# Part products of the last seven-product pair in another order, the weight's low part on GpSimd, and later residual additions

## The chip, the cores and the metric

The kernel runs on the 8 cores of one Trainium2 chip. Every core runs the same program on its own 512 rows of the adjacency matrix. The time is the device time of the slowest core, in microseconds, taken as the median over runs.

Engine names: PE is TensorE (PEld its weight loads), DVE is VectorE, ACT is ScalarE, POOL is GpSimd, SP is SyncE, which issues the DMAs here.

## The reference

```
support = x @ weight                     # [4096, 512] @ [512, 512]
output  = adj @ support + bias           # [4096, 4096] @ [4096, 512]
x       = layernorm(x + output)          # per row, eps 1e-5, no gain and no offset
```

All of it is fp32. The kernel computes `(adj @ x) @ weight` instead of `adj @ (x @ weight)`: the aggregate `adj @ x` of one core is 512 x 512, and the second product is small.

## The kernel before

**Precision.** A TensorE operand is split into a high part (the value written as fp32r) and a low part (value minus high part). Each product becomes three matmuls: high by high, low by high, high by low (`products`, lines 526 to 530). ACT makes the high parts, DVE the low ones (`low`, line 391: a subtraction that reads the value and the high part from SBUF).

**First stage, the aggregate.** The 4096 nodes come in 20 pieces (`PIECES`, `KINDS`). Pieces 0 to 7 hold one block of 128 nodes, pieces 8 to 19 hold two. Of the latter, seven are of kind "W": their two blocks are multiplied in the manner of Strassen, with seven part products of half size in place of eight. DVE forms the sums for these (`make_sums`). Four of the part products go to `agg` directly, or to a quarter of it. The other ones, numbered 0 to 3, are collected over all seven W pieces in the four banks of `acc` (`part_products`). The last W piece is piece 18 (`LAST_SEVEN`); piece 19, of the plain kind "S", follows it and closes `agg`, feature block by feature block (`agg_complete`, line 593).

**The join.** After the last W piece the four collected products have to be combined and added to `agg`. ACT copies product 0 to `joined` (line 345). DVE then makes four quarters from it (lines 457, 460, 462, 466), each with one operand in SBUF and one in PSUM. In the kernel before, `joined` is the space of `w_raw`, so that the join can only begin when the weight's parts are done. Then, for five parts of the aggregate (`AGG_PARTS`: three whole feature blocks and two halves of the last), DVE adds `agg` (line 474), ACT writes the high part (line 349) and DVE the low part (line 479).

**Second stage.** PE multiplies the aggregate's parts by the weight's (lines 596 to 639) in five groups, `finish`: three row tiles of 512 columns, then the left and the right half of the last tile. The right half has its residual added by PE itself, through an identity matrix (lines 612 to 615), from `residual_hi` (ACT, line 353) and `residual_lo` (DVE, line 482, a subtraction with two SBUF operands).

**The weight.** It is centred along its rows first: ACT copies it with a row sum (line 326), DVE makes `w_shift` from the sum (line 437), ACT writes `w_hi` (line 331) and DVE `w_lo` (line 447).

**Residual and layer norm.** POOL adds the bias to the four row tiles of `residual` (line 289, four additions of 128 x 512 that read two SBUF operands). DVE adds residual and `row_shift` to each finished group (line 491, `y`), ACT squares and sums it (line 368), DVE makes the variance (line 497), POOL its power -0.5 (line 294), and ACT (line 374, tiles 0 and 1, and line 384) or DVE (lines 511 and 519) scale. SP stores a tile when it is scaled.

**Order.** Every engine runs its instructions in the order written, and waits stand in that order too: on ACT the squares and the scaling of all groups are one queue behind `residual_hi`; on DVE the additions of `y` and the variances are one queue behind `residual_lo`.

Of the kernel before, what the change touches and what calls it, by code (L numbers as in the profile page):

```python
# [79 lines left out]

HOMES = homes()
IDLE = next(q for q in range(PART_QUARTERS - SUMS + 1)
            if q + SUMS <= HOMES[LAST_PIECE][0] or HOMES[LAST_PIECE][0] + COLUMNS["S"] <= q)

# [6 lines left out]
def build_program():  # L91
# [18 lines left out]
    with ExitStack() as ctx:  # L110
# [37 lines left out]
        normal = sums[:, 1].rearrange("p (t h) c -> p t (h c)", h=2)  # L148
        joined = w_raw
        part_products = acc[:].rearrange("p m (f c) -> p m f c", f=2)  # L150
# [23 lines left out]
        sums_lo_ready = sem("sums_lo_ready")  # L174
        part_products_complete = sem("part_products_complete")
        first_product_copied = sem("first_product_copied")
# [3 lines left out]
        lower_right_ready = sem("lower_right_ready")  # L180
        joined_added = sem("joined_added")
        w_hi_ready = sem("w_hi_ready")
        w_lo_ready = sem("w_lo_ready")
# [97 lines left out]
        @block.gpsimd  # L281
        def _(pool):

            pool.wait_ge(w_lo_ready, FBLOCKS)
            pool.wait_ge(row_sum_ready, TILES)
            pool.wait_ge(bias_landed, DMA)
            pool.wait_ge(rows_landed, DMA)
            for t in range(TILES):
                nc.gpsimd.tensor_tensor(residual[:, t], residual[:, t], bias_all[:], ALU.add).then_inc(residual_ready, 1)  # L289

            pool.wait_ge(exponent_ready, 1)
            for t in range(TILES):
                pool.wait_ge(variance_ready, t + 1)
                nc.gpsimd.tensor_tensor(rstd[:, t], variance[:, t], exponent[:], ALU.pow).then_inc(rstd_ready, 1)

        @block.scalar
        def _(act):
# [32 lines left out]
            for f in range(FBLOCKS):  # L330
                nc.scalar.activation(w_hi[:, f], w_raw[:, f], ACT.Identity,
                                     bias=w_shift[:, f:f + 1]).then_inc(w_hi_ready, 1)
            act.wait_ge(bias_landed, DMA)
# [8 lines left out]

            act.wait_ge(w_lo_ready, FBLOCKS)
            act.wait_ge(part_products_complete, 1)
            nc.scalar.activation(joined[:, 0:2, 0:HALF], part_products[:, 0], ACT.Copy).then_inc(first_product_copied, 1)

            for n, (f, rows) in enumerate(AGG_PARTS):
                act.wait_ge(joined_added, n + 1)
                nc.scalar.activation(agg_hi[:, f, rows], joined[:, f, rows], ACT.Copy).then_inc(agg_hi_ready, 1)  # L349

            act.wait_ge(residual_ready, TILES)
            act.wait_ge(row_shift_ready, 1)
# [35 lines left out]
        def _(dve):  # L388
# [25 lines left out]
            for i, kind in enumerate(KINDS):  # L414
# [7 lines left out]
                else:  # L422
# [6 lines left out]
                    if i < LAST_PIECE and KINDS[i + 1] == "W":  # L429
                        make_sums(i + 1)  # L430
                    if kind == "W":
# [3 lines left out]
                if i == WEIGHT_SUMMED:  # L435
                    dve.wait_ge(w_sum_ready, FBLOCKS)
                    nc.vector.tensor_scalar(w_shift[:], w_sum[:], -1.0 / FEATURES, 0.0, ALU.mult,
                                            ALU.add).then_inc(w_shift_ready, 1)

# [3 lines left out]

            dve.wait_ge(w_shift_ready, 1)
            for f in range(FBLOCKS):
                dve.wait_ge(w_hi_ready, f + 1)
                low_of_shifted(w_lo[:, f], w_raw[:, f], w_shift[:, f:f + 1], w_hi[:, f]).then_inc(w_lo_ready, 1)
            dve.wait_ge(row_sum_ready, TILES)
            dve.wait_ge(bias_sum_ready, 1)
            nc.vector.tensor_scalar(row_shift[:], row_sum[:], bias_sum[:], -1.0 / FEATURES, ALU.add,  # L450
                                    ALU.mult).then_inc(row_shift_ready, 1)
# [3 lines left out]
            dve.wait_ge(part_products_complete, 1)  # L455
            dve.wait_ge(first_product_copied, 1)
            nc.vector.tensor_tensor(lower[:, :, right_half], upper[:, :, left_half], part_products[:, 2],
                                    ALU.add).then_inc(base_ready, 1)
            dve.wait_ge(base_ready, 1)
            nc.vector.tensor_tensor(upper[:, :, right_half], lower[:, :, right_half], part_products[:, 1],  # L460
                                    ALU.subtract).then_inc(upper_right_ready, 1)
            nc.vector.tensor_tensor(lower[:, :, left_half], lower[:, :, right_half], part_products[:, 3],
                                    ALU.subtract).then_inc(lower_left_ready, 1)
            dve.wait_ge(upper_right_ready, 1)
            dve.wait_ge(lower_left_ready, 1)
            nc.vector.tensor_tensor(lower[:, :, right_half], lower[:, :, left_half], part_products[:, 1],
# [3 lines left out]
            for n in range(len(AGG_PARTS) + 1):  # L470
# [5 lines left out]
                if n > 0:  # L476
                    f, rows = AGG_PARTS[n - 1]
                    dve.wait_ge(agg_hi_ready, n)
                    low(agg_lo[:, f, rows], joined[:, f, rows], agg_hi[:, f, rows]).then_inc(agg_lo_ready, 1)

            dve.wait_ge(residual_hi_ready, 1)
# [41 lines left out]
        def _(pe):  # L523
# [45 lines left out]
            for i, kind in list(enumerate(KINDS))[OPENING:LAST_PIECE]:  # L569

                pe.wait_ge(lo_ready, i - OPENING + 1)
                if kind == "W":
                    w = SEVENTHS.index(i)
                    opens, closes = w == 0, i == LAST_SEVEN
                    part_product(part_products[:, 0], i, 0, 1, opens, closes)
                    part_product(agg_quarters[:, 0:2, 0], i, 2, 3, False, False)
                    pe.wait_ge(sums_lo_ready, w + 1)
                    part_product(part_products[:, 3], i, 6, 9, opens, closes)
                    part_product(part_products[:, 1], i, 8, 7, opens, closes)
                    last = part_product(part_products[:, 2], i, 10, 11, opens, closes)  # L580
                    if closes:
                        last.then_inc(part_products_complete, 1)
                    part_product(agg_quarters[:, 0:2, 1], i, 12, 5, False, False)
# [86 lines left out]
```

## Time and profile before

| what | us |
|---|---|
| median of 3 runs | 109.54 (109.41 to 109.92) |
| the profiled execution, its time | 109.42 |
| its span on the slowest core (core 7) | 107.9 |
| spans of the eight cores | 107.0 to 107.9 |
| PE busy, of the span | 100.3 (93%) |
| DVE busy | 83.2 (77%) |
| ACT busy | 57.5 (53%) |
| POOL busy | 7.4 (7%) |

The profile is of core 7. The time of an execution is 1.5 us more than this core's span. Matmul records overlap, since the matmuls are pipelined, so that PE's load is read from the starts of its rows and not from their lengths. A row that merges several instructions says how many (x4).

### The profile page before, as it was taken

The page shows a single profiled execution, that of the slowest core. Times are in us where ns is not written, and L with a number is a line of the kernel's source. Part 1 is how long each engine was busy: PE and PEld are TensorE (multiplying, and loading weights), DVE is VectorE, ACT ScalarE, POOL GpSimd, SP SyncE. Part 2 cuts the span into 40 slices and gives each one's busy share as a digit, 9 for nine tenths or more (in the row PEclk, how much of TensorE's full clock was granted, in tenths as well). Part 3 has the DMA queues.
Part 4 walks back from the last instruction along what each step waited for, and adds up shares of the span by engine and source line. Part 5 has one row for each costly group of instructions (what it writes and reads, how often), then busy time and mean ns, then how long its engine had stood idle before and what let it go on. Part 6 is the DMA issues. An engine that isn't in the chain of part 4 may idle for free.

```text
span 107.9 us, 1717 instructions; the slowest of 8 cores (107.0 to 107.9 us)
## 1 busy us (share of the span) xinstructions
PE 100.3 (93%) x592; PEld 87.9 (81%) x592; DVE 83.2 (77%) x103; ACT 57.5 (53%) x72; POOL 7.4 (7%) x12
## 2 busy tenths in 40 slices
PE   5895999999999999999999999999999999999920
PEld 4664888888888998889999889999999987688910
DVE  0327944919989999999999999999999389853440
ACT  5222273375299309694138743988469804634530
POOL 0000000000000000000000000000000395003130
PEclk9999999999999999999999999999999999999996
DMA  1989999999999999999999950000000000000252
GB/s 34 227 245 333 317 290 342 358 346 298 349 346 358 343 328 334 288 336 315 346 304 280 332 92 0 0 0 0 6 0 0 0 0 0 0 3 0 103 194 97
DMA packets 5384, 20.36 MB, mean 189 GB/s; under 512 B 512, under 2 KB 640, under 8 KB 3840
## 3 DMA queue, kind: packets, MB, share of 16 engines
q1 hardware_dynamic: 5376, 20.25, 58.7%
q8 instruction: 5, 0.08, 0.3%
q14 instruction: 3, 0.02, 0.1%
HBM read 19.20 MB, written 1.05 MB: 188 GB/s over the span
## 4 chain that ended last, share of the span: by engine, by line
PE 79%; DMA 6%; DVE 5%; ACT 3%; issue 2%; SPq 1%; POOLq 1%; DVEq 0%; ACTq 0%
PE agg L528 14%; PE agg L529 14%; PE agg L530 14%; PE acc L530 6%; PE acc L529 6%; PE acc L528 6%; DMA raw<-operands 6%; PE acc L605 3%; PE agg L559 3%; PE acc L600 3%; PE acc L599 3%; PE agg L562 3%; PE agg L565 3%; ACT hi L349 1%; DVE w_raw L474 1%
## 5 line engine op out<-in xcount | busy, mean ns | idle before, releaser
L393 DVE TENSOR_TENSOR lo<-raw,hi 128x512 fp32r<-128x512 f32 (+3 forms) x24 | 33.7, 1420 | 5.5 <-ACT hi L322 5.5
L528 PE MATMUL agg<-hi 128*128 128x512 f32 (+1 forms) x98 | 33.7, 344 | 0.0
L529 PE MATMUL agg<-lo,hi 128*128 128x512 f32 (+1 forms) x98 | 33.7, 344 | 0.0
L530 PE MATMUL agg<-hi,lo 128*128 128x512 f32 (+1 forms) x98 | 33.7, 344 | 0.0
L314 ACT ACTIVATE hi<-sums 128x2048 fp32r<-128x2048 f32 x7 | 13.4, 1920 | 17.4 <-DVE sums L411 17.4
L530 PEld LDWEIGHTS agg<-hi,lo 128*128 128x128 f32 x98 | 18.6, 190 | 2.2
L528 PEld LDWEIGHTS agg<-hi 128*128 128x128 f32 x98 | 18.6, 190 | 2.1
L529 PEld LDWEIGHTS agg<-lo,hi 128*128 128x128 f32 x98 | 18.6, 190 | 2.1
L322 ACT ACTIVATE hi<-raw 128x2048 fp32r<-128x2048 f32 (+1 forms) x9 | 13.7, 1530 | 6.1 <-DMA raw<-operands 6.1
L393 DVE TENSOR_TENSOR lo<-sums,hi 128x2048 fp32r<-128x2048 f32 x7 | 16.0, 2286 | 0.4 <-ACT hi L314 0.4
L530 PE MATMUL acc<-hi,lo 128*128 128x256 f32 x56 | 15.8, 283 | 0.0
L529 PE MATMUL acc<-lo,hi 128*128 128x256 f32 x56 | 15.8, 283 | 0.0
L528 PE MATMUL acc<-hi 128*128 128x256 f32 x56 | 15.8, 283 | 0.0
L320 ACT ACTIVATE hi<-raw 128x1536 fp32r<-128x1536 f32 x7 | 10.3, 1478 | 2.7 <-PE agg L530 1.6
L289 POOL TENSOR_TENSOR residual<-residual,bias_all 128x512 f32<-128x512 f32 x4 | 5.1, 1301 | 84.7 <-ACT sums L338 84.7
L529 PEld LDWEIGHTS acc<-lo,hi 128*128 128x128 f32 x56 | 10.7, 192 | 0.1
L528 PEld LDWEIGHTS acc<-hi 128*128 128x128 f32 x56 | 10.7, 192 | 0.1
L530 PEld LDWEIGHTS acc<-hi,lo 128*128 128x128 f32 x56 | 10.7, 192 | 0.0
L417 DVE CAST hi<-raw 128x512 fp32r<-128x512 f32 x4 | 1.7, 426 | 5.9 <-DMA raw<-operands 5.9
L605 PE MATMUL acc<-w_hi,lo 128*128 128x512 f32 (+1 forms) x16 | 5.8, 371 | 0.2 <-DVE lo L393 0.2
L599 PE MATMUL acc<-w_hi,hi 128*128 128x512 f32 (+1 forms) x16 | 5.9, 368 | 0.0
L559 PE MATMUL agg<-hi 128*128 128x512 f32 x16 | 4.5, 401 | 1.5 <-DVE hi L417 1.5
(68 smaller groups left out, 107.9 us busy)
## 6 DMA issues: line engine op xcount, KB each, us to landing
raw<-operands SPq DMA_DIRECT2D x12, 1024.0 KB, 10.8
raw<-operands SPq DMA_DIRECT2D x8, 256.0 KB, 6.3
raw<-operands SPq DMA_DIRECT2D x4, 512.0 KB, 10.5
w_raw<-weight SPq DMA_DIRECT2D x1, 1024.0 KB, 12.6
residual<-x_rows SPq DMA_DIRECT2D x1, 1024.0 KB, 10.8
out<-sums SPq DMA_DIRECT2D x4, 256.0 KB, 2.1
bias_all<-bias SPq DMA_DIRECT2D x1, 256.0 KB, 7.5
eye_raw<-identity SPq DMA_DIRECT2D x1, 64.0 KB, 10.6
```

Of the source, the lines that this page charges most:

```text
L289: nc.gpsimd.tensor_tensor(residual[:, t], residual[:, t], bias_all[:], ALU.add).then_inc(residual_ready, 1)
L314: nc.scalar.activation(quarters(hi, i - 1, 6, 14), sums[:, w % 2], ACT.Copy).then_inc(sums_hi_ready, 1)
L320: nc.scalar.activation(quarters(hi, i, 0, 6), raw_quarters(i, 1, 7), ACT.Copy).then_inc(hi_ready, 1)
L322: nc.scalar.activation(quarters(hi, i, 0, COLUMNS[kind]), raw_piece(i), ACT.Copy).then_inc(hi_ready, 1)
L393: return nc.vector.tensor_tensor(destination, source, high.bitcast(FP32), ALU.subtract)
L528: nc.tensor.matmul(target, left_hi, right_hi, start=start, stop=False)
L529: nc.tensor.matmul(target, left_hi, right_lo, start=False, stop=False)
L530: return nc.tensor.matmul(target, left_lo, right_hi, start=False, stop=stop)
L559: nc.tensor.matmul(agg[:, f], cut(hi, i, 0, f), part(hi, i, 2, 4), start=i == 0, stop=False)
L562: nc.tensor.matmul(agg[:, f], cut(lo, i, 0, f), part(hi, i, 2, 4), start=False, stop=False)
L599: nc.tensor.matmul(target, agg_hi[:, f, cuts[t]], w_hi[:, f, columns], start=f == 0 and j != right, stop=False)
L605: return nc.tensor.matmul(target, agg_lo[:, f, cuts[t]], w_hi[:, f, columns], start=False, stop=f == FBLOCKS - 1)
```

## The change

- **Order of the last W piece on PE.** Product 0 comes first, as before; then products 2, 3 and 1, each with a semaphore of its own, and the three products that go to `agg` come last. Before, one of the latter stood second, and one semaphore told of all four.
- **`joined` gets a space of its own**, the raw operands of piece 17, which are no longer needed then. So ACT's copy of product 0 no longer waits for the weight; it stands ahead of the bias and row sums in ACT's queue. DVE's four quarters follow the products' own semaphores.
- **The weight's parts.** `w_shift` is made one instruction earlier on DVE. ACT shifts the weight in place (four instructions) and makes `w_hi` by one more copy of 128 x 2048. The low part is a plain subtraction, and POOL does it (four of 128 x 512), after DVE's last subtraction of the first stage.
- **The residual additions on POOL** wait for the aggregate's last low part (`agg_lo_ready`, all five), and run in the order of tiles 0, 3, 1, 2. `residual_hi` waits for the first two of them, and the `y` of a tile for its own.
- **`row_shift`** moves on DVE behind the aggregate's low parts.

On ACT before, between the weight's high part and the squares of tile 0 (`hi` in the L349 rows is the aggregate's high part):

```order
L331 ACTIVATE w_hi<-w_raw,w_shift 128x512 [waits w_shift_ready]
L331 ACTIVATE w_hi<-w_raw,w_shift 128x512 x3
L334 ACTIVATE sums,bias_sum<-bias_all 128x512 [waits bias_landed]
L338 ACTIVATE sums,row_sum<-residual 128x512 [waits rows_landed,bias_sum_ready]
L338 ACTIVATE sums,row_sum<-residual 128x512 x3
L341 ACTIVATE eye<-eye_raw 128x128 [waits eye_landed]
L345 ACTIVATE w_raw<-acc 128x2x256 [waits w_lo_ready,part_products_complete]
L349 ACTIVATE hi<-w_raw 128x512 [waits joined_added] x3
L349 ACTIVATE hi<-w_raw 128x256 [waits joined_added] x2
L353 ACTIVATE residual_hi<-residual,row_shift 128x256 [waits residual_ready,row_shift_ready]
L368 ACTIVATE sums,squares<-sums 128x512 [waits y_ready,row_sum_ready]
```

and the same place of ACT after (`raw<-acc` is the copy of product 0, L362 the aggregate's high part):

```order
L341 ACTIVATE w_raw<-w_raw,w_shift 128x512 [waits w_shift_ready]
L341 ACTIVATE w_raw<-w_raw,w_shift 128x512 x3
L344 ACTIVATE w_hi<-w_raw 128x2048 [waits w_shifted]
L347 ACTIVATE raw<-acc 128x2x256 [waits lo_ready,first_product_complete]
L351 ACTIVATE sums,bias_sum<-bias_all 128x512 [waits sums_lo_ready,bias_landed]
L355 ACTIVATE sums,row_sum<-residual 128x512 [waits rows_landed,bias_sum_ready]
L355 ACTIVATE sums,row_sum<-residual 128x512 x3
L358 ACTIVATE eye<-eye_raw 128x128 [waits eye_landed]
L362 ACTIVATE hi<-raw 128x512 [waits joined_added] x3
L362 ACTIVATE hi<-raw 128x256 [waits joined_added] x2
L366 ACTIVATE residual_hi<-residual,row_shift 128x256 [waits residual_ready,row_shift_ready]
L381 ACTIVATE sums,squares<-sums 128x512 [waits y_ready]
```

The copy of product 0 moved ahead of the bias and row sums, and a copy for `w_hi` came in; `residual_hi` kept its place ahead of the squares.

On POOL before, all that stands in its queue ahead of the powers:

```order
L281 UNCONDITIONAL_BRANCH [waits barrier_Pool_Activation_PE_DVE_SP_gather]
L289 TENSOR_TENSOR residual<-residual,bias_all 128x512 [waits w_lo_ready,row_sum_ready,bias_landed,rows_landed]
L289 TENSOR_TENSOR residual<-residual,bias_all 128x512 x3
L294 TENSOR_TENSOR rstd<-variance,exponent 128x1 [waits exponent_ready,variance_ready]
L294 TENSOR_TENSOR rstd<-variance,exponent 128x1 [waits variance_ready] x3
```

and after:

```order
L292 TENSOR_TENSOR w_lo<-w_raw,w_hi 128x512 [waits lo_ready,w_hi_ready]
L292 TENSOR_TENSOR w_lo<-w_raw,w_hi 128x512 x3
L299 TENSOR_TENSOR residual<-residual,bias_all 128x512 [waits agg_lo_ready,row_sum_ready,bias_landed,rows_landed]
L299 TENSOR_TENSOR residual<-residual,bias_all 128x512 x3
L304 TENSOR_TENSOR rstd<-variance,exponent 128x1 [waits exponent_ready,variance_ready]
L304 TENSOR_TENSOR rstd<-variance,exponent 128x1 [waits variance_ready] x3
```

Four subtractions came in, and the four residual additions now wait for the aggregate's low parts in place of the weight's.

On DVE after, from the aggregate's last low parts to the second tile's `y` (before, the same rows stood there without `row_shift`, L489, which was made ahead of the join):

```order
L406 TENSOR_TENSOR lo<-raw,hi 128x256 [waits agg_hi_ready] x2
L489 TENSOR_SCALAR row_shift<-row_sum,bias_sum 128x4 [waits row_sum_ready,bias_sum_ready]
L455 SCALAR_TENSOR_TENSOR residual_lo<-residual,row_shift,residual_hi 128x256 [waits residual_hi_ready]
L502 SCALAR_TENSOR_TENSOR sums<-acc,row_shift,residual 128x512 [waits residual_ready,row_shift_ready,acc_complete]
L508 TENSOR_SCALAR variance<-squares 128x1 [waits squares_ready]
L502 SCALAR_TENSOR_TENSOR sums<-acc,row_shift,residual 128x512 [waits residual_ready,row_shift_ready,acc_complete]
```

`residual_lo` still stands ahead of the first `y`, and `row_shift` came in ahead of it.

The core of the diff:

```diff
-        joined = w_raw
+        joined = raw[:, JOINED:JOINED + SUMS].rearrange("p (f h) c -> p f (h c)", h=2)
...
         def _(pool):
-            pool.wait_ge(w_lo_ready, FBLOCKS)
+            pool.wait_ge(lo_ready, LAST_PIECE - OPENING + 1)
+            pool.wait_ge(w_hi_ready, 1)
+            for f in range(FBLOCKS):
+                nc.gpsimd.tensor_tensor(w_lo[:, f], w_raw[:, f], w_hi[:, f].bitcast(FP32), ALU.subtract).then_inc(w_lo_ready, 1)
+
+            pool.wait_ge(agg_lo_ready, len(AGG_PARTS))
             pool.wait_ge(row_sum_ready, TILES)
...
-            for t in range(TILES):
+            for t in (0, LAST, 1, 2):
                 nc.gpsimd.tensor_tensor(residual[:, t], residual[:, t], bias_all[:], ALU.add).then_inc(residual_ready, 1)
...
-            act.wait_ge(residual_ready, TILES)
+            act.wait_ge(residual_ready, 2)
             act.wait_ge(row_shift_ready, 1)
...
-                dve.wait_ge(residual_ready, t + 1)
+                dve.wait_ge(residual_ready, (1, 3, 4, 2)[t])
...
+                    if i == LAST_SEVEN:
+                        part_product(part_products[:, 0], i, 0, 1, opens, True).then_inc(first_product_complete, 1)
+                        pe.wait_ge(sums_lo_ready, w + 1)
+                        part_product(part_products[:, 2], i, 10, 11, opens, True).then_inc(third_product_complete, 1)
+                        part_product(part_products[:, 3], i, 6, 9, opens, True).then_inc(fourth_product_complete, 1)
+                        part_product(part_products[:, 1], i, 8, 7, opens, True).then_inc(second_product_complete, 1)
+                        part_product(agg_quarters[:, 0:2, 0], i, 2, 3, False, False)
```

## Rows read from the trace of the kernel before

**Rows 1.** Stretches: us; busy us (count) of PE, PEld, DVE, ACT, POOL; clock; DMA

```profile
91.00:94.50 3.50, 3.26 (x14) 2.24 (x14) 3.22 (x8) 1.84 (x4) 0.00 (x0) 1.00 0.00 0
94.50:103.20 8.70, 8.69 (x51) 7.50 (x49) 4.05 (x11) 3.83 (x11) 1.64 (x3) 1.00 0.09 33
```

**Rows 2.** Chain of work that ended last, 84 to 93.3: start, us, what

```profile
85.31 0.49 ACT w_raw L345
...
88.08 0.70 DVE w_raw L466
...
90.32 0.64 ACT hi L349
...
92.50 0.70 PE acc L605 x2
```

**Rows 3.** Timeline of PE: start, us, engine, line, operation, out<-in, shapes

```profile
80.48 0.28 PE L528 MATMUL acc<-hi 128*128 128x256 f32 x1
...
85.52 0.40 PE L528 MATMUL agg<-hi 128*128 128x512 f32 x1
...
90.76 0.39 PE L530 MATMUL agg<-hi,lo 128*128 128x512 f32 x1
...
94.43 0.40 PE L599 MATMUL acc<-w_hi,hi 128*128 128x512 f32 x1
```

**Rows 4.** Timeline of DVE and ACT, 76 to 82; brackets: idle before, releaser

```profile
76.81 2.29 DVE L393 TENSOR_TENSOR lo<-sums,hi 128x2048 fp32r<-128x2048 f32 x1
...
79.09 2.29 DVE L393 TENSOR_TENSOR lo<-raw,hi 128x2048 fp32r<-128x2048 f32 x1
79.27 2.57 ACT L331 ACTIVATE w_hi<-w_raw,w_shift 128x512 fp32r<-128x512 f32 x4 [2.43 <-DVE w_shift L437]
```

**Rows 5.** Timeline of POOL's additions and DVE's last operations on the aggregate

```profile
85.38 5.06 POOL L289 TENSOR_TENSOR residual<-residual,bias_all 128x512 f32<-128x512 f32 x4 [84.69 <-ACT sums L338]
...
90.46 0.69 DVE L393 TENSOR_TENSOR lo<-w_raw,hi 128x512 fp32r<-128x512 f32 x1 [0.23 <-ACT hi L349]
...
92.27 0.42 DVE L474 TENSOR_TENSOR w_raw<-agg,w_raw 128x256 f32<-128x256 f32 x1
...
94.23 0.42 DVE L393 TENSOR_TENSOR lo<-w_raw,hi 128x256 fp32r<-128x256 f32 x1 [0.28 <-ACT hi L349]
```

**Rows 6.** Timeline of ACT and DVE, residual parts to the last variance

```profile
94.04 0.49 ACT L353 ACTIVATE residual_hi<-residual,row_shift 128x256 fp32r<-128x256 f32 x1
...
94.63 0.48 DVE L442 SCALAR_TENSOR_TENSOR residual_lo<-residual,row_shift,residual_hi 128x256 fp32r<-128x256 f32 x1
...
95.25 0.75 DVE L491 SCALAR_TENSOR_TENSOR sums<-acc,row_shift,residual 128x512 f32<-128x512 f32 x1
...
96.15 0.63 ACT L368 ACTIVATE sums<-sums 128x512 f32<-128x512 f32 x1 [1.62 <-DVE sums L491]
...
96.98 0.15 DVE L497 TENSOR_SCALAR variance<-squares 128x1 f32<-128x1 f32 x1 [0.98 <-ACT sums L368]
...
100.18 0.75 DVE L491 SCALAR_TENSOR_TENSOR sums<-acc,row_shift,residual 128x512 f32<-128x512 f32 x1 [0.90 <-PE acc L605]
...
101.03 0.63 ACT L368 ACTIVATE sums<-sums 128x512 f32<-128x512 f32 x1 [1.38 <-DVE sums L491]
...
101.66 0.71 ACT L374 ACTIVATE sums<-sums,rstd 128x512 f32<-128x512 f32 x1
...
102.27 0.40 ACT L368 ACTIVATE sums<-sums 128x256 f32<-128x256 f32 x1
...
102.87 0.15 DVE L508 TENSOR_SCALAR left_variance<-squares 128x1 f32<-128x1 f32 x1 [0.71 <-ACT sums L368]
...
102.98 0.49 DVE L511 TENSOR_SCALAR sums<-sums,rstd 128x512 f32<-128x512 f32 x1
...
103.28 0.38 ACT L368 ACTIVATE sums<-agg 128x256 f32<-128x256 f32 x1 [0.52 <-PE agg L605]
...
103.86 0.21 DVE L516 TENSOR_SCALAR variance<-squares,left_variance 128x1 f32<-128x1 f32 x1 [0.40 <-ACT sums L368]
```

More of the change, by code:

```diff
@@ L81 @@
 HOMES = homes()
+JOINED = PIECES[LAST_PIECE - 2][0] % RAW_BLOCKS * BLOCK_QUARTERS
 IDLE = next(q for q in range(PART_QUARTERS - SUMS + 1)
@@ L174, in build_program @@
         sums_lo_ready = sem("sums_lo_ready")
-        part_products_complete = sem("part_products_complete")
+        first_product_complete = sem("first_product_complete")
+        second_product_complete = sem("second_product_complete")
+        third_product_complete = sem("third_product_complete")
+        fourth_product_complete = sem("fourth_product_complete")
         first_product_copied = sem("first_product_copied")
@@ L181, in build_program @@
         joined_added = sem("joined_added")
+        w_shifted = sem("w_shifted")
         w_hi_ready = sem("w_hi_ready")
@@ L330, in _ @@
             for f in range(FBLOCKS):
-                nc.scalar.activation(w_hi[:, f], w_raw[:, f], ACT.Identity,
-                                     bias=w_shift[:, f:f + 1]).then_inc(w_hi_ready, 1)
+                nc.scalar.activation(w_raw[:, f], w_raw[:, f], ACT.Identity,
+                                     bias=w_shift[:, f:f + 1]).then_inc(w_shifted, 1)
+            act.wait_ge(w_shifted, FBLOCKS)
+            nc.scalar.activation(w_hi[:], w_raw[:], ACT.Copy).then_inc(w_hi_ready, 1)
+            act.wait_ge(lo_ready, LAST_PIECE - 2 - OPENING + 1)
+            act.wait_ge(first_product_complete, 1)
+            nc.scalar.activation(joined[:, 0:2, 0:HALF], part_products[:, 0], ACT.Copy).then_inc(first_product_copied, 1)
+            act.wait_ge(sums_lo_ready, len(SEVENTHS))
             act.wait_ge(bias_landed, DMA)
@@ L341, in _ @@
             nc.scalar.activation(eye[:], eye_raw[:], ACT.Copy).then_inc(eye_ready, 1)
-            act.wait_ge(w_lo_ready, FBLOCKS)
-            act.wait_ge(part_products_complete, 1)
-            nc.scalar.activation(joined[:, 0:2, 0:HALF], part_products[:, 0], ACT.Copy).then_inc(first_product_copied, 1)
             for n, (f, rows) in enumerate(AGG_PARTS):
@@ L430, in _ @@
                         make_sums(i + 1)
+                    if i == WEIGHT_SUMMED:
+                        dve.wait_ge(w_sum_ready, FBLOCKS)
+                        nc.vector.tensor_scalar(w_shift[:], w_sum[:], -1.0 / FEATURES, 0.0, ALU.mult,
+                                                ALU.add).then_inc(w_shift_ready, 1)
                     if kind == "W":
@@ L434, in _ @@
                         low(quarters(lo, i, 6, 14), sums[:, w % 2], quarters(hi, i, 6, 14)).then_inc(sums_lo_ready, 1)
[L435 to L438, printed above, removed]
             def low_of_shifted(destination, source, shifting, high):
                 return nc.vector.scalar_tensor_tensor(destination, source, shifting, high.bitcast(FP32), ALU.add, ALU.subtract)
[L444 to L451, printed above, removed]
             upper, lower = joined[:, 0:2], joined[:, 2:4]
             left_half, right_half = slice(0, HALF), slice(HALF, FEATURES)
-            dve.wait_ge(part_products_complete, 1)
             dve.wait_ge(first_product_copied, 1)
+            dve.wait_ge(third_product_complete, 1)
             nc.vector.tensor_tensor(lower[:, :, right_half], upper[:, :, left_half], part_products[:, 2],
@@ L459, in _ @@
             dve.wait_ge(base_ready, 1)
+            dve.wait_ge(fourth_product_complete, 1)
+            nc.vector.tensor_tensor(lower[:, :, left_half], lower[:, :, right_half], part_products[:, 3],
+                                    ALU.subtract).then_inc(lower_left_ready, 1)
+            dve.wait_ge(second_product_complete, 1)
             nc.vector.tensor_tensor(upper[:, :, right_half], lower[:, :, right_half], part_products[:, 1],
                                     ALU.subtract).then_inc(upper_right_ready, 1)
-            nc.vector.tensor_tensor(lower[:, :, left_half], lower[:, :, right_half], part_products[:, 3],
-                                    ALU.subtract).then_inc(lower_left_ready, 1)
+            dve.wait_ge(lower_left_ready, 1)
             dve.wait_ge(upper_right_ready, 1)
-            dve.wait_ge(lower_left_ready, 1)
             nc.vector.tensor_tensor(lower[:, :, right_half], lower[:, :, left_half], part_products[:, 1],
@@ L479, in _ @@
                     low(agg_lo[:, f, rows], joined[:, f, rows], agg_hi[:, f, rows]).then_inc(agg_lo_ready, 1)
+            dve.wait_ge(row_sum_ready, TILES)
+            dve.wait_ge(bias_sum_ready, 1)
+            nc.vector.tensor_scalar(row_shift[:], row_sum[:], bias_sum[:], -1.0 / FEATURES, ALU.add,
+                                    ALU.mult).then_inc(row_shift_ready, 1)
             dve.wait_ge(residual_hi_ready, 1)
@@ L573, in _ @@
                     w = SEVENTHS.index(i)
[L574 to L582, printed above, removed]
+                    opens = w == 0
+                    if i == LAST_SEVEN:
[5 more added lines that the diff above has]
+                        part_product(agg_quarters[:, 0:2, 0], i, 2, 3, False, False)
+                    else:
+                        part_product(part_products[:, 0], i, 0, 1, opens, False)
+                        part_product(agg_quarters[:, 0:2, 0], i, 2, 3, False, False)
+                        pe.wait_ge(sums_lo_ready, w + 1)
+                        part_product(part_products[:, 3], i, 6, 9, opens, False)
+                        part_product(part_products[:, 1], i, 8, 7, opens, False)
+                        part_product(part_products[:, 2], i, 10, 11, opens, False)
                     part_product(agg_quarters[:, 0:2, 1], i, 12, 5, False, False)
```

## The prediction

> **What bounds the kernel now.** I first read the busy time by stretch. PE is at work in nearly every stretch at a granted clock of 1.00 (2.4 GHz); of the 3.50 us from 91.0 it is busy for 3.26, of the 8.70 that follow for 8.69 [rows 1]. So the kernel is bound by PE, but for the opening, this one hole and the 4.7 us behind PE's last matmul. Then I read the chain of waits around the hole. It leaves PE: ACT copies product 0 at 85.31, DVE's four quarters follow up to 88.08, ACT makes high parts up to 90.96, DVE a low part, and PE goes on at 92.50 [rows 2]. The timeline of PE sizes the hole. The last piece's 24 matmuls of 512 columns start from 85.52 to 90.76, at 23 pitches of 0.228, so it ends at 90.99. The twelve matmuls of the first group need 2.73 and could be over at 93.72; the second group starts at 94.43 [rows 3]. The hole is worth **0.71 us**, and that is all that a join made sooner can give.
>
> Last I read the tail: on ACT and DVE the residual parts, `y`, squares, variances, up to the last variance at 103.86 [rows 6]. The last squares (103.28) were released by PE: before, this chain keeps up with PE. Who sets the end after the change is the question.
>
> **The join.** The collected products of the last W piece begin at 80.48 [rows 3]. The chain shows product 0 copied only at 85.31 [rows 2], since the weight's parts and the sums of bias and rows are ahead of it in ACT's queue. After the change: `w_shift` takes the place in front of DVE's subtraction at 76.81 and is done at about 76.97, no longer behind it, near 79.2. ACT, idle since 76.84 (2.43 ahead of 79.27), shifts the weight in 2.57 to about 79.7 [rows 4]; the one copy of 128 x 2048 takes no longer than DVE's subtraction of that size, 2.29, so it ends by 82.0. The copy of product 0 (0.5) ends near 82.5. Six matmuls of 256 columns make a product: 42 lie between 80.48 and 85.52, so 0.72 each [rows 3]. The four are complete near 81.4, 82.1, 82.8 and 83.5. DVE's last subtraction still ends at 81.4 (79.09 and 2.29) [rows 4]. From ACT's copy to the end of the four quarters it took 85.31 to 88.78 before, 3.5 us [rows 2]; so, from a copy that starts at 82.0, they end at about 85.5. The first feature block of `agg` is complete at about 87.1 (a quarter of 85.52 to 90.99, and 0.2 of pipeline). The join thus has over 1 us to spare, and the additions to `agg` follow PE's own pace. PE finds its operands and the hole closes: −0.71 on PE, whose last matmul ends at about 102.5.
>
> POOL's four subtractions for `w_lo` are of the shape of its residual additions, 5.06 for four [rows 5]. From 82.0 they last to 87.1; PE wants them at 91.0. Cover: four microseconds. DVE's 2.7 us for `w_lo` are taken off an engine that is not the bound there: nothing. The order of PE's products moves no work: nothing. Beside POOL's subtractions DVE runs only the quarters, with one operand in PSUM, as beside the additions before.
>
> **The residual.** This is where the time goes. POOL's additions started at 85.38 and were over at 90.44, under the join [rows 5]. Now they wait for the aggregate's last low part. That was done at 94.65 (94.23 and 0.42). Its five operations from the first half of the last block took 2.38 from 92.27 [rows 5]; they now start when PE's last matmul has landed (90.76, 0.39 long, and 0.10 of hand-over), so at 91.25, and end at 93.63. With 0.25 for four waits in POOL's queue (an estimate: 0.14 passes with three, from 95.11 to 95.25 on DVE [rows 6]), POOL starts at 93.88. Two additions, 2.53, are over at 96.41. Only then may ACT make `residual_hi`, and both ACT's squares and DVE's `y` are queued behind that. By the spacings of [rows 6]:
>
> - `residual_hi` 96.55; `residual_lo` 0.59 behind, 97.14; `y` of tile 0 another 0.62, 97.76, where it was 95.25.
> - Squares of tile 0 (0.90 behind) 98.66; variance (0.83) 99.49; `y` of tile 1 with 0.25 for the variance and three waits 99.74.
> - Squares 100.59 (0.85, as from 100.18 to 101.03); variance 101.42; `y` of tile 2 101.67; its squares 102.52.
> - Scaling of tile 1 103.15 (0.63); squares of the left half 103.76 (0.61); squares of the right half 104.2 (the left one's 0.40 and a little). PE had been done since 102.5, so PE's gain is not seen.
> - DVE: the left variance 104.36 (0.60 behind its squares), scaling of tile 2 104.47 (0.11), 0.49 long, and the last variance at **104.9**, where it was 103.86.
>
> What follows (power, scaling, store) is as before. PE's own wait for `residual_lo` falls at 100.6 and costs nothing. POOL's powers are queued behind its additions, which end at 98.9, ahead of the first variance. `row_shift` lies in DVE's idle time. So without any collision the chain ends 1.0 us later.
>
> One cost no row shows: `residual_lo` reads two SBUF operands on DVE while POOL adds, reading two as well. Before, POOL's additions lay beside DVE operations with one SBUF operand; the next with two started at 90.46, 0.02 behind POOL's end at 90.44 [rows 5]. DVE asks at 97.14. The third addition then runs to 97.68, the fourth to 98.94. The cost is bounded by 0 (beside the quarters, with one SBUF operand, the four additions kept an even 5.06 and a quarter its 0.70 [rows 2, 5]) and by 1.80 (wait for all of POOL's queue). A gain is excluded, as nothing is taken off that path. The rows nearest in shape say 0 but lack just the second operand, so I take a value between: the end of the addition that runs, **0.54**.
>
> The Trainium skill's page "SBUF — State Buffer", section "Who interferes with whom", says that a DVE instruction with two SBUF inputs contends with a GpSimd instruction that reads SBUF, and that the pair of ports is held for a whole instruction. No run here shows it yet. By that rule the sum is 110.96 or, if POOL keeps the ports to its last addition, 112.2; without it, 110.4. It speaks against this change.
>
> **Sum.** Against the profiled execution: 109.42 + 1.0 + 0.54 = 110.96. The median of the runs is 0.12 above that execution, so **111.1 us**.
>
> **The rivals.**
>
> - *No collision.* DVE's `residual_lo` runs beside the addition unhindered: 109.54 + 1.0 = **110.5**. For it speaks the even pace beside one-operand operations; against it, that every two-operand operation of DVE lay outside POOL's additions [rows 5].
> - *POOL first.* The four additions are queued back to back (5.06 for four, no gap [rows 5]), and DVE comes in only behind the last: 1.80 in place of 0.54, **112.3**. For it speaks that lack of a gap; against it, that DVE asks before the fourth begins.
> - *Faster.* POOL's additions run quicker when DVE stands still. DVE ran the quarters beside them before [rows 2, 5], and is idle now. Two additions precede `residual_hi`. To lose nothing they would have to shrink from 2.53 by 1.0, to 0.77 each; at 0.40 each (1.7 sooner) PE sets the end again, at 109.54 − 0.71 = **108.8**. Against it: DVE's operations in that stretch took one SBUF operand and were not stretched either, so there is no sign that either side paid.
> - *No difference.* The tail's spacings are partly waits, which shrink if several instructions are late together (the 0.25 twice, 0.49 of the scaling ahead of the last variance): some 0.5 less, and no collision: **110.0**.
>
> That the join is not made sooner would leave the hole open on PE, and the low parts up to 1.0 us later; it would make things worse, so it is no case of its own.
>
> **How the numbers follow.** Forecast (collision with one addition) 0.42; no collision 0.27; POOL first 0.16; no difference 0.09; faster 0.06. All of the first three are over 110.1, the bound of 0.5%, about what a measurement of this kernel can tell from no change. So faster 0.06, same 0.09, slower 0.85. The range reaches from 109.9, the lower end of no collision (its chain could be 0.5 too long), to 112.4, the end of POOL first; what is left out is faster and the rest of the errors.
>
> **What would show it.** Right: PE without a hole between 91 and 94; POOL's additions beginning near 93.9; `y` of tile 0 at 97.8 to 98.4 in place of 95.25; the last squares released by ACT's own queue, not by PE; the chain of waits through POOL's residual addition. The collision: a gap on DVE, or a longer `residual_lo`, that ends with POOL's third addition. Wrong: `y` of tile 0 before 96, a last variance that still follows PE, or a hole on PE behind the last piece.

## The result and the profile after

The changed kernel takes **111.27 us** (median of 5 runs, 111.10 to 111.39); the one before took 109.54 on the same chip. The ratio is 1.0153, its 95% interval 1.0122 to 1.0183. Below, a run's mean span is the mean over its eight cores; ratios and mean spans leave out executions in which one die was disturbed.

The profiled execution took 111.39; its slowest core is core 0, span 109.8, where rows of before are of core 7. The last W piece begins at 81.01 instead of 80.48, so 0.53 is added to every predicted position; in the mean of the eight cores it begins at 80.28 and began at 80.21, so this shift belongs to these two cores and not to the change. First the busy time of the stretches that answer to [rows 1], with their columns:

```profile
91.50:95.00 3.50, 3.50 (x17) 2.90 (x16) 2.47 (x7) 1.18 (x3) 0.49 (x1) 1.00 0.00 0
95.00:103.70 8.70, 7.95 (x48) 6.92 (x46) 3.45 (x7) 2.70 (x7) 5.81 (x6) 1.00 0.01 3
```

PE's 0.24 of idle time in the first stretch is gone, at the same granted clock of 1.00, and PE is done before the second ends. The timeline of all engines shows how; it answers to [rows 3 to 6] (columns as in [rows 3], in brackets the idle time before and its releaser):

```profile
78.34 2.57 ACT L341 ACTIVATE w_raw<-w_raw,w_shift 128x512 f32<-128x512 f32 x4 [0.23 <-DVE w_shift L446]
81.00 1.92 ACT L344 ACTIVATE w_hi<-w_raw 128x2048 fp32r<-128x2048 f32 x1
81.01 0.28 PE L539 MATMUL acc<-hi 128*128 128x256 f32 x1
...
82.82 0.57 ACT L347 ACTIVATE raw<-acc 128x512 f32<-128x512 f32 x1
83.06 5.05 POOL L292 TENSOR_TENSOR w_lo<-w_raw,w_hi 128x512 fp32r<-128x512 f32 x4 [82.37 <-ACT w_hi L344]
...
85.82 0.69 DVE L472 TENSOR_TENSOR raw<-raw,acc 128x512 f32<-128x512 f32 x1
...
87.70 0.69 DVE L480 TENSOR_TENSOR raw<-agg,raw 128x512 f32<-128x512 f32 x1 [1.20 <-PE agg L541]
...
91.29 0.39 PE L541 MATMUL agg<-hi,lo 128*128 128x512 f32 x1
91.51 0.39 PE L616 MATMUL acc<-w_hi,hi 128*128 128x512 f32 x1
...
93.75 0.43 DVE L406 TENSOR_TENSOR lo<-raw,hi 128x256 fp32r<-128x256 f32 x1 [0.28 <-ACT hi L362]
...
94.23 0.39 PE L616 MATMUL acc<-w_hi,hi 128*128 128x512 f32 x1
94.51 5.21 POOL L299 TENSOR_TENSOR residual<-residual,bias_all 128x512 f32<-128x512 f32 x4 [6.39 <-DVE lo L406]
...
97.19 0.51 ACT L366 ACTIVATE residual_hi<-residual,row_shift 128x256 fp32r<-128x256 f32 x1 [3.54 <-POOL residual L299]
97.81 0.76 DVE L455 SCALAR_TENSOR_TENSOR residual_lo<-residual,row_shift,residual_hi 128x256 fp32r<-128x256 f32 x1 [3.49 <-ACT residual_hi L366]
98.24 1.47 POOL L299 TENSOR_TENSOR residual<-residual,bias_all 128x512 f32<-128x512 f32 x1
98.49 0.74 DVE L502 SCALAR_TENSOR_TENSOR sums<-acc,row_shift,residual 128x512 f32<-128x512 f32 x1
...
100.20 0.15 DVE L508 TENSOR_SCALAR variance<-squares 128x1 f32<-128x1 f32 x1 [0.98 <-ACT sums L381]
100.81 0.75 DVE L502 SCALAR_TENSOR_TENSOR sums<-acc,row_shift,residual 128x512 f32<-128x512 f32 x1 [0.46 <-issue]
...
102.67 0.28 PE L622 MATMUL agg<-w_hi,lo 128*128 128x256 f32 x1
...
105.21 0.36 ACT L381 ACTIVATE sums<-agg 128x256 f32<-128x256 f32 x1
...
105.92 0.21 DVE L527 TENSOR_SCALAR variance<-squares,left_variance 128x1 f32<-128x1 f32 x1
```

PE goes from its last matmul of `agg` (91.29) to the first group (91.51) at its own pitch. From the start of the last W piece to the start of PE's last matmul it now takes 21.66 on every core; before it took 21.72 to 22.57. So the hole is closed everywhere, but it was not 0.71 everywhere: it was 0.06 to 0.91, and 0.57 in the mean of the cores (0.77 on core 7 by this measure). Likewise the last low part ends 13.17 behind the start of that piece, where it was 14.18 on core 7 and 13.99 in the mean.

But POOL begins to add the residual at 94.51, ACT waits 3.54 for two additions, and `y` of tile 0 starts at 98.49. The last squares (105.21) no longer carry a wait for PE, as they did in [rows 6]: they follow ACT's own queue and start 2.5 us behind PE's last matmul. The chain of waits (start, us, what) holds one thing that nobody had predicted:

```profile
95.75 1.29 POOL residual L299
...
97.19 0.52 ACT residual_hi L366
...
100.38 0.02 DVEq L501
100.40 0.41 issue
100.81 0.76 DVE sums L502
```

Behind the first variance DVE stands still for 0.41 with all its waits passed; at `y` of tile 2 the same piece is 0.04. I call this the pause.

For what follows one length is used: from the end of the aggregate's last low part to the start of the last variance. It leaves out when a core's data came. Before it is 9.17 to 9.24 on the eight cores (9.21 in [rows 5, 6]), after **11.74 to 11.77**. On core 0: 94.18 to 105.92. Where PE sets the end, the last variance starts 0.95 to 0.96 behind PE's last matmul, as on all cores before; after it is 3.25 to 3.28.

### The profile page after: what moved, and what is told of

The parts are those of the page before. It is cut to its first block, busy times and chain, and to the rows that moved or that the text cites. A ratio compares the mean times of both kernels' runs of the same rounds, so it can differ in the third digit from the quotient of the medians.

```text
span 109.8 us, 1719 instructions; the slowest of 8 cores (108.5 to 109.8 us)
## 1 busy us (share of the span) xinstructions
PE 100.7 (92%) x592; PEld 88.6 (81%) x592; DVE 80.7 (74%) x99; ACT 59.4 (54%) x73; POOL 12.7 (12%) x16
## 4 chain that ended last, share of the span: by engine, by line
PE 70%; DMA 8%; issue 6%; DVE 6%; ACT 4%; SPq 2%; POOL 1%; POOLq 1%; DVEq 0%; ACTq 0%
PE agg L540 15%; PE agg L541 15%; PE agg L539 15%; DMA raw<-operands 8%; PE acc L541 6%; PE acc L540 6%; PE acc L539 6%; DVE lo L406 2%; PE agg L570 2%; DVE sums L502 2%; ACT sums L381 2%; PE agg L573 2%; PE agg L576 2%; POOL residual L299 1%; SPq L262 1%
## 5 line engine op out<-in xcount | busy, mean ns | idle before, releaser
L406 DVE TENSOR_TENSOR lo<-raw,hi 128x512 fp32r<-128x512 f32 (+4 forms) x29 | 36.5, 1274 | 5.4 <-ACT hi L332 5.0
L292 POOL TENSOR_TENSOR w_lo<-w_raw,w_hi 128x512 fp32r<-128x512 f32 x4 | 5.0, 1302 | 82.4 <-ACT w_hi L344 82.4
L315 ACT ACTIVATE hi<-raw 128x512 fp32r<-128x512 f32 x4 | 2.5, 630 | 7.9 <-DMA raw<-operands 7.9
```

The lines of the kernel that those rows point to most:

```text
L292: nc.gpsimd.tensor_tensor(w_lo[:, f], w_raw[:, f], w_hi[:, f].bitcast(FP32), ALU.subtract).then_inc(w_lo_ready, 1)
L315: nc.scalar.activation(quarters(hi, i, 0, 2), raw_x(i), ACT.Copy).then_inc(x_hi_ready, 1)
L406: return nc.vector.tensor_tensor(destination, source, high.bitcast(FP32), ALU.subtract)
```

## The experiments

Two theories of the loss were on trial. *Late residual* (mine, R for short): the additions on POOL come too late, and DVE's and ACT's queues put `residual_hi` and `residual_lo` ahead of `y`. *Other work* (W): the weight's low part on POOL, the additional copy or PE's new order costs it. Two smaller costs were to be sized: the *collision* with POOL, and the *pause*, with the theory (S) that it belongs to a place in DVE's instruction stream.

**1. The additions early again.** After, without POOL's wait:

```diff
-            pool.wait_ge(agg_lo_ready, len(AGG_PARTS))
```

> The changed kernel, but GpSimd's four residual additions no longer wait for the aggregate's low parts: they follow its four subtractions for the weight at once. Theory R (the late additions, with the residual's parts ahead of the y of tile 0 in two queues, set the end): the y of tile 0 comes at the pace of TensorE again, the last squares are released by TensorE, and the time falls to 108.8 (before less the closed hole of 0.71); up to 109.4 if the additions, now beside VectorE's three low parts of 128 x 512 with two SBUF operands, lengthen these. Theory W (the other parts of the change cost the time: the weight's low part on GpSimd, the extra copy on ScalarE, the order of the products): it stays at 111.0 or above.

109.91 us, ratio 1.0034 (0.9991 to 1.0077): the loss is gone, but no gain shows, and the time is above the 109.4 that was expected at most. Timeline of this kernel:

```profile
87.19 5.94 POOL L298 TENSOR_TENSOR residual<-residual,bias_all 128x512 f32<-128x512 f32 x4
...
89.01 1.27 DVE L405 TENSOR_TENSOR lo<-raw,hi 128x512 fp32r<-128x512 f32 x1
...
90.81 1.18 DVE L405 TENSOR_TENSOR lo<-raw,hi 128x512 fp32r<-128x512 f32 x1
...
92.13 0.70 PE L621 MATMUL acc<-w_hi,lo 128*128 128x512 f32 x2 [0.21 <-DVE lo L405]
92.24 1.44 DVE L405 TENSOR_TENSOR lo<-raw,hi 128x512 fp32r<-128x512 f32 x1
...
93.82 0.47 PE L621 MATMUL acc<-w_hi,lo 128*128 128x512 f32 x1 [0.54 <-DVE lo L405]
...
98.65 0.75 DVE L501 SCALAR_TENSOR_TENSOR sums<-acc,row_shift,residual 128x512 f32<-128x512 f32 x1 [0.45 <-issue]
```

Here the additions lie beside DVE's low parts, which read two SBUF operands: 1.18 to 1.44 each where they take 0.68 alone, and POOL pays too (5.94 for four; 5.06 before). PE waits for them. From the start of the last W piece to PE's last matmul this kernel takes 22.08 to 22.97 on the eight cores: 0.98 more in the mean than without a hole, where the old hole was 0.57. So a larger hole stands in place of the old one; the difference, 0.41, is close to the 0.39 by which the mean span is above that of before. This speaks for late residual and against other work: PE sets the end again (the last variance starts 0.95 to 0.96 behind its last matmul). The pause is here as well, though nothing is late, and here it costs nothing.

**2. Two additions kept behind `residual_lo`.** This takes the collision away alone:

```diff
-            for t in (0, LAST, 1, 2):
+            for n, t in enumerate((0, LAST, 1, 2)):
+                if n == 2:
+                    pool.wait_ge(residual_lo_ready, 1)
```

> The changed kernel, but GpSimd's third and fourth residual additions wait for residual_lo, so that no addition runs beside it; nothing else moves. Theory C (residual_lo, 0.76 us beside the third addition in the changed kernel, is held up by it): it takes 0.48 as in the kernel before, the y of tile 0 comes 0.28 sooner, and the time is 111.0. Rival (it is long for another reason, such as where its operands lie): it stays at 0.76, and the time at 111.27. The unexplained 0.41 us ahead of the y of tile 1: if GpSimd's fourth addition has to do with it, it changes; if it belongs to VectorE's own instruction stream, it stays.

111.13 us, ratio 1.0128 (1.0060 to 1.0196). In the timeline `residual_lo` is back at its 0.48, and `y` follows 0.41 behind its start instead of 0.68:

```profile
98.37 0.48 DVE L457 SCALAR_TENSOR_TENSOR residual_lo<-residual,row_shift,residual_hi 128x256 fp32r<-128x256 f32 x1 [3.49 <-ACT residual_hi L368]
98.78 0.74 DVE L504 SCALAR_TENSOR_TENSOR sums<-acc,row_shift,residual 128x512 f32<-128x512 f32 x1
...
101.10 0.75 DVE L504 SCALAR_TENSOR_TENSOR sums<-acc,row_shift,residual 128x512 f32<-128x512 f32 x1 [0.46 <-issue]
```

The length is 11.47 to 11.48 on all cores: the collision is worth **0.28**. The pause stays.

**3. `y` first.** After, with POOL in the order of tiles 0, 1, 3, 2, and the residual's parts moved back in both queues:

```diff
-            for t in (0, LAST, 1, 2):
+            for t in (0, 1, LAST, 2):
...
             add_squares(0)
+            act.wait_ge(residual_ready, 3)
+            act.wait_ge(row_shift_ready, 1)
+            nc.scalar.activation(residual_hi[:], residual[:, LAST, HALF:FEATURES], ACT.Identity,
...
             add_residual(1)
+            dve.wait_ge(residual_hi_ready, 1)
+            low_of_shifted(residual_lo[:], residual[:, LAST, HALF:FEATURES], row_shift[:, LAST:LAST + 1],
```

> The changed kernel, with the residual's parts taken out of the way: GpSimd adds in the order of tiles 0, 1, 3, 2; ScalarE makes residual_hi behind the squares of tile 0, VectorE residual_lo behind the y of tile 1. The additions still wait for the aggregate's last low part. Theory R: the y of tile 0 comes 2.5 us sooner than in the changed kernel (one addition and two residual parts are no longer ahead of it), the chain of y, squares and variances keeps up with TensorE, and the time is 108.8 to 109.2. Theory W: about 111.

109.14 us, ratio 0.9948 (0.9898 to 0.9999), mean span 106.83 against 107.39 before. Again, on another chip, with five rounds:

> e3 once more, as the measure for e7 and against the kernel before: 0.5% faster than before, as in its first run (0.9948); by the closed hole of 0.71 us it would be 0.9935.

109.90 us, ratio 0.9984 (0.9952 to 1.0015), mean span 106.99 against 107.61. From the first one's timeline:

```profile
96.22 0.75 DVE L497 SCALAR_TENSOR_TENSOR sums<-acc,row_shift,residual 128x512 f32<-128x512 f32 x1 [1.73 <-POOL residual L299]
...
103.22 0.38 ACT L376 ACTIVATE sums<-agg 128x256 f32<-128x256 f32 x1 [0.28 <-PE agg L620]
```

The additions start as late as after, and yet the length is 9.44: `y` starts 1.86 behind the last low part, where it was 4.31. PE releases the last squares again, and the last variance starts 0.95 to 0.96 behind its last matmul. So lateness alone does not cost the time; it does together with the queues' order. The closed hole, 0.57 in the mean of the cores, shows in the mean spans with 0.56 and 0.62. The second ratio misses the 0.5% that was expected of it, and the ratios leave open if this is faster than before by more than half a per cent.

**4. The late additions alone,** put into the kernel before, with order and counts of the changed one:

```diff
-            pool.wait_ge(w_lo_ready, FBLOCKS)
+            pool.wait_ge(agg_lo_ready, len(AGG_PARTS))
...
-            for t in range(TILES):
+            for t in (0, LAST, 1, 2):
...
-            act.wait_ge(residual_ready, TILES)
+            act.wait_ge(residual_ready, 2)
...
-                dve.wait_ge(residual_ready, t + 1)
+                dve.wait_ge(residual_ready, (1, 3, 4, 2)[t])
```

> The kernel before, with only the residual part of the change: GpSimd's additions wait for the aggregate's last low part and run in the order of tiles 0, 3, 1, 2, with the changed waits of their readers. Theory R: the chain is that of the changed kernel, but starts from low parts that end 1.0 us later: 111.27 + 1.0 = 112.3. Theory W: about 109.5, as before.

112.05 us, ratio 1.0204 (1.0116 to 1.0292). This one part of the change makes the whole loss. With the hole still open it should make more; the intervals of the two ratios overlap, so that is not shown. The timeline has the collision, but no pause ahead of tile 1's `y`, which follows 0.25 behind the variance, and the length is 11.38 to 11.40. (Experiment 6 tells where the pause is.)

```profile
98.90 0.77 DVE L442 SCALAR_TENSOR_TENSOR residual_lo<-residual,row_shift,residual_hi 128x256 fp32r<-128x256 f32 x1 [3.62 <-ACT residual_hi L353]
...
101.31 0.15 DVE L497 TENSOR_SCALAR variance<-squares 128x1 f32<-128x1 f32 x1 [0.98 <-ACT sums L368]
101.56 0.75 DVE L491 SCALAR_TENSOR_TENSOR sums<-acc,row_shift,residual 128x512 f32<-128x512 f32 x1
```

**5. PE's old order of products** in the kernel of experiment 3, with one semaphore for all four. Its core:

```diff
-                    if i == LAST_SEVEN:
-                        part_product(part_products[:, 0], i, 0, 1, opens, True).then_inc(first_product_complete, 1)
...
+                    last = part_product(part_products[:, 0], i, 0, 1, opens, closes)
+                    part_product(agg_quarters[:, 0:2, 0], i, 2, 3, False, False)
```

> e3 with TensorE's products of the last seven-product piece in the order of the kernel before (0, one for the aggregate, 3, 1, 2, then two for the aggregate), told by one semaphore. By the prediction the order of the products is worth nothing, since the join has over 1 us to spare: the four quarters end up to 1 us later, the first addition to the aggregate up to 0.9 later, TensorE still finds the first two high parts in time, and the time is that of e3 within 0.2 us. Rival (the order is what closes the hole): the hole on TensorE opens again, and 0.3 to 0.7 us of e3's gain are lost.

109.99 us, ratio 0.9967 (0.9922 to 1.0012), mean span 106.98, where experiment 3 had 106.99 beside the same runs of before. In the trace PE has no hole on any core (21.66 from the last W piece to its last matmul), and the last low part ends only 0.15 later than in experiment 3. The order of the products is worth nothing.

**6. Where is the pause?** Spare writes of 128 x 1 on DVE, which do nothing for the output, shift what follows in its queue. They stand behind `row_shift`, in DVE's idle time; N is 2, 4 or 6:

```diff
+            for k in range(N):
+                nc.vector.memset(spare[:, k:k + 1], 0.0)
```

> The changed kernel with two tiny writes to a spare tile (128 x 1 each) put into VectorE's queue behind row_shift, where it idles for 3.5 us. They do no work for the output. The question is the 0.41 us that VectorE loses ahead of the y of tile 1, on all cores of the changed kernel and of e1 and e2 (same VectorE code from row_shift on), but not in e3 and e4 (other code there). Theory S (it belongs to a place in VectorE's instruction stream): with two instructions more ahead, that place falls on another instruction that waits anyway; the gap from the variance of tile 0 to the y of tile 1 goes from 0.61 to 0.25, and the time from 111.2 to 110.9. Rival (it belongs to this y itself, to what it reads or to the neighbours on the other engines): 0.61 and 111.2 as before.

> The changed kernel with four tiny writes to a spare tile (128 x 1 each, no work for the output) behind row_shift on VectorE. With two of them (e5) the pause of 0.41 moved from directly ahead of the y of tile 1 to two queue entries earlier, directly behind the variance of tile 0, and cost the same. Theory S (the pause belongs to a place in VectorE's instruction stream): with four it falls ahead of that variance's wait, where VectorE idles 0.98 us for the squares anyway; from the variance to the y of tile 1 it is 0.25 in place of 0.61, all that follows comes 0.36 sooner, and the time is 1.012 of before (110.9) in place of 1.015. Rival (it comes with the first y after a variance, whatever stands ahead): 0.61 and 1.015.

> As e8, with six tiny writes in place of four. With two of them the pause on VectorE stood two queue entries earlier (directly behind the variance of tile 0), with four three entries earlier (between that variance's wait and the variance), and cost 0.4 each time. Theory S (it belongs to a place in the instruction stream, which the writes push along): with six it falls ahead of that wait, where VectorE idles 0.98 us for the squares anyway, and is hidden: from the y of tile 0 to its variance 1.71 us as in the changed kernel, from there to the y of tile 1 0.25, and from the aggregate's last low part to the last variance 11.74 - 0.36 = 11.4. Rival (it follows the squares' wait or the variance, whatever stands ahead): 2.09 and 0.25, or 1.71 and 0.61, and 11.74 as in the changed kernel and in e8.

Ratios: two 1.0149 (1.0101 to 1.0196), four 1.0097 (1.0058 to 1.0135), six 1.0162 (1.0106 to 1.0218), each beside other runs of before. They cannot tell 0.36 us (0.3%) apart; the traces can. From the chains of waits, two writes and then four:

```profile
100.37 0.06 DVE variance L511
100.43 0.41 issue
100.85 0.02 DVEq L503
```

```profile
99.79 0.02 DVEq L510
99.81 0.41 issue
100.23 0.07 DVE variance L511
```

`y` has three waits, each an entry of DVE's queue. After, the pause lies behind the third. With two writes it lies behind the first (the other two are L503 and L504): two entries earlier. With four it lies ahead of the variance: four entries earlier. Both still cost it: lengths 11.72 to 11.78 and 11.74 to 11.75. My expectation that it would be hidden there missed both times. With six it is gone from this stretch (`y` of tile 1 is 0.24 behind the variance), and the length is 11.37 to 11.40. So the pause costs **0.36** here and belongs to a place in the instruction stream, not to a wait or a datum. The same two writes at the very start of the program cost as much as behind `row_shift` (ratio 1.0144, 1.0096 to 1.0192; length 11.75 to 11.78):

> As e5, but the two tiny writes stand at the start of VectorE's program, 100 us away. Theory S, if the place is a fixed distance from the start: same as e5, 0.25 and 110.9. If the place is set by what VectorE did shortly before (idle time behind row_shift): 0.61 and 111.2.

From the chain of waits of this kernel (core 0):

```profile
99.01 0.06 DVE variance L511
99.07 0.41 issue
99.49 0.02 DVEq L503
```

The pause has moved by two entries here too, to the same place as with two writes behind `row_shift`. So its place is counted from the start of the program, the first of the two cases in that expectation (its 0.25 missed with both pairs of writes).

The other traces agree. Counted from the first entry of DVE that a trace records, with the waits, the 188th comes 0.41 to 0.42 behind the end of the wait ahead of it, on every core of twelve traces out of fourteen. In the other two something lies over it: with six writes the collision (0.48 to 0.49), in experiment 5 a variance ahead of it (it comes 0.20 behind the variance's end, where a wait elsewhere comes 0.11 before). In the kernel before, the 188th entry is the third wait of tile 0's `y`. There the pause lies for the most part under `residual_lo`: the 0.62 from `residual_lo` to `y` in [rows 6] holds 0.21 of it, since this spacing is 0.40 to 0.41 in experiments 1 and 2, where the pause is elsewhere. In experiment 3 the entry is `residual_lo`, where PE sets the end. In experiment 4 it is the third wait of tile 0's `y` again, behind the collision (core 0):

```profile
97.90 0.02 DVEq L489
97.92 0.42 issue
98.34 0.02 DVEq L490
```

The change leaves seven entries fewer on DVE ahead of tile 0's `y`. That moved the pause to `y` of tile 1, where nothing covers it.

**7. Both causes removed.** Experiment 2's edit on the kernels with four and with six writes:

> e2 and e8 together: GpSimd's last two additions wait for residual_lo, and four tiny writes stand behind row_shift on VectorE. If the collision (0.28) and the pause (0.36) are separate costs, both go: from the aggregate's last low part to the last variance 11.74 - 0.28 - 0.36 = 11.1 us, and 1.009 of before (110.6). What is left then, about 1.0 us, is the queue behind the late additions alone. If they are one cost: 11.4 and 110.9.

> e10 with e2: GpSimd's last two additions wait for residual_lo as well. If collision and pause are separate and both gone: 11.74 - 0.28 - 0.36 = 11.1 us from the aggregate's last low part to the last variance, and about 0.6 us less than the changed kernel. If the pause is not hidden: 11.47, as in e9.

With four, ratio 1.0068 (1.0031 to 1.0106) and length 11.47 to 11.48: 0.28 off, the pause stays, so this one removed only the collision. With six, ratio 1.0137 (1.0082 to 1.0191) and 11.31 to 11.32: `y` of tile 0 is 0.61 behind `residual_lo`, where experiment 2 had 0.41. With six writes the 188th entry is this `y`, and the pause shows when the collision no longer covers it, so the 11.1 that was expected missed. 11.75 − 0.28 − 0.36 + 0.20 = 11.31: the parts add up.

## Why the prediction was right, and where it was not

The forecast of 111.1 missed the 111.27 by 0.17, and its sign and mechanism held. Three of its terms were mis-sized and hide each other. Positions are on core 0, forecasts shifted by 0.53.

- **The hole closes: right.** The second group starts 2.72 behind the first, with no wait. PE's last matmul starts at 102.67.
- **The join has over 1 us to spare: right.** DVE waits 1.20 for `agg` behind the quarters. The product order is worth nothing (experiment 5), and POOL's `w_lo` ends at 88.11, more than 3 us ahead of its use. `w_shift` came 0.7 and the end of the quarters 0.5 later than forecast, at no cost.
- **The residual's chain becomes the bound: right.** Experiments 1, 3 and 4 show it from three sides. POOL started at 94.51 (forecast 94.41), `residual_hi` at 97.19 (97.08), the last variance at 105.92 (105.97 with the collision).
- **The chain without a collision: 0.17 too long.** It was forecast at 11.27 (93.63 to 104.9); without collision and pause it is 11.10 to 11.11 (experiment 2 less 0.36). I gave POOL's start 0.25, it took 0.33; and I gave `y` 0.62 behind `residual_lo`, from [rows 6], where it took 0.41 once nothing was in its way. I took the 0.62 for waits; 0.21 of it was the pause, which stood there before.
- **The collision: real, but 0.28 instead of 0.54.** The step failed at "the end of the addition that runs". `residual_lo` did wait for that end (third addition 97.0 to 98.24 or a little later; `residual_lo` ended at 98.57), but I let its whole 0.48 run behind the end. Some 0.2 of the 0.48 had passed by then: it ended some 0.3 behind. The Trainium skill, page "SBUF — State Buffer", section "Who interferes with whom", says that a DVE instruction with two SBUF inputs contends with a GpSimd instruction that reads SBUF, and that the contention is an exclusive lock; the trace agrees, with 0.76 for 0.48 here and 1.18 to 1.44 for 0.68 in experiment 1.
- **The spacing of `y` of tile 1: wrong.** "0.25 for the variance and three waits" took 0.61, since the pause lies there. The kernel before has the same pause, ahead of tile 0's `y`; what I missed is that it stays at its count of entries while the change takes seven of them away ahead of it. Here it cost 0.36.

The terms together: +0.17 too much for the chain, +0.26 too much for the collision, 0.36 missing for the pause. The position of the last variance so came out within 0.05, by luck in part.

The 0.17 in the time lies elsewhere. I took core 7's gain for all: its last low part ends 1.01 sooner behind the last W piece, but in the mean of the cores it is 0.82. With a length that grew by 2.55, the mean loss is 1.73, as much as the medians differ by (111.27 and 109.54). That fits, but it is not shown, since the time is that of the slowest core.

Of the rivals, *POOL first* falls: DVE came in between the third and the fourth addition, though they stood back to back, and it was POOL's fourth that took 1.47 instead of 1.28. *No collision* falls by the 0.76. *Faster* falls: beside an idle DVE two additions still took 2.53 (experiment 2). *No difference* falls, as the spacings shrank by 0.17, not 0.5, and that was mostly the pause, which went elsewhere.

Open: what the pause is. That it stays at one count of DVE's entries from the start, on all eight cores, makes me think of the supply of instructions; that is argued, not shown. Open too is why the hole before differed from core to core.

## What to carry to other kernels

An operation moved behind a late event should be followed through every in-order queue in which its consumers stand: here the additions did no harm once `y` stood ahead of `residual_hi` and `residual_lo`. A gain on the bounding engine is worth only what the next chain leaves of it, so cost that chain to its end before counting the gain. And check a total that came out right spacing by spacing: wrong terms can cancel. A spacing read from a trace can hold a cost that moves elsewhere when the code ahead of it gets shorter.

## What the runs showed of the hardware

- A DVE operation with two SBUF operands that meets a POOL addition ends only behind the POOL instruction that runs (0.28 to 0.76 lost), and POOL's next one is stretched (1.47 for 1.28; 1.73 to 1.77 in experiment 1). The profile shows this as a longer operation, not as idle time. DVE operations with one operand in PSUM kept 0.69 (quarters) and 0.74 (`y`) beside POOL.
- DVE paused for 0.41 with every wait passed, on every core, ahead of its 188th entry, waits counted; twelve of the fourteen traces show it plainly. Two, four or six tiny writes ahead of it moved it by as many entries to earlier work, and two at the program's start did the same as two close by.
